# Turned maxima in another bank, and a new order of VectorE's work in the attention stage

## The diff under test

The turned maxima go to bank TAIL instead of MAX + 2, with waits for that bank's other users in place of the waits of the scores by query. TensorE issues the first unit of scores by query of the next half right behind the turned maxima. VectorE makes the split pieces of the entry after next behind the maxima of the next entry instead of ahead of them. The turned queries are evacuated by VectorE for every entry, not for the first alone. Some of TensorE's and ScalarE's other work moves by a place.

```diff
--- before.py
+++ after.py
@@ -1165,12 +1165,6 @@
                                          w.bank(parts_bank(b, n)).bitcast(BF16)[:, 0:8 * T].rearrange("p (h t) -> p h t", h=8),
                                          ACT.Copy).then_inc(S["k_t_done"], 1)
 
-                def evacuate_queries(b, n):
-                    act.wait_ge(S["tr_ps"], turned(b, n + 2))
-                    nc.scalar.activation(q_t[b][:, 8 * n:8 * n + 8, :],
-                                         w.bank(PREP).bitcast(BF16)[:, 0:8 * T].rearrange("p (h t) -> p h t", h=8),
-                                         ACT.Copy).then_inc(S["q_t_done"], 1)
-
                 def later_queries(b, place, halves=slice(0, 2), parts=2):
                     act.wait_ge(S["q_t_done"], 2 * b + halves.stop)
                     act.wait_ge(S["max_ps"], max(NU * (b - 1), 0))
@@ -1235,32 +1229,25 @@
                 exp(0, 0)
                 exp(0, 1)
                 evacuate_keys(1, 1)
-                exp(0, 2)
-                exp(0, 3)
-                evacuate_queries(1, 0)
-                exp(0, 4)
-                evacuate_queries(1, 1)
-                exp(0, 5)
+                for i in range(2, 7):
+                    exp(0, i)
                 later_queries(1, 2)
                 later_queries(1, 1)
-                exp(0, 6)
                 first_part(w, act, 2)
                 for i in range(7, 10):
                     exp(0, i)
                 evacuate_values(w, act, 2)
                 exp(0, 10)
                 exp(0, 11)
+                evacuate_keys(2, 0)
                 exp(0, 12)
-                evacuate_keys(2, 0)
 
                 for b in TURNS:
                     evacuate_keys(b + 1, 1)
                     exp(b - 1, 13)
-                    evacuate_queries(b + 1, 0)
                     exp(b - 1, 14)
                     exp(b - 1, 15)
                     exp(b, 0)
-                    evacuate_queries(b + 1, 1)
                     at(b - 2, evacuate_o_n)
                     exp(b, 1)
                     evacuate_o(b - 1)
@@ -1270,10 +1257,11 @@
                     later_queries(b + 1, 1)
                     exp(b, 4)
                     at(b + 2, lambda n: first_part(w, act, n))
-                    exp(b, 5)
+                    for i in range(5, 9):
+                        exp(b, i)
                     at(b + 2, lambda n: evacuate_values(w, act, n))
-                    for i in range(6, 11):
-                        exp(b, i)
+                    exp(b, 9)
+                    exp(b, 10)
                     at(b + 2, evacuate_keys, 0)
                     exp(b, 11)
                     exp(b, 12)
@@ -1331,12 +1319,11 @@
 
                 def place_maxima(b, half):
                     dve.wait_ge(S["neg_ps"], 2 * b + half + 1)
-                    got = w.bank(MAX + 2).bitcast(BF16)[ROWS:ROWS_MAX, 0:T]
+                    got = w.bank(TAIL).bitcast(BF16)[ROWS:ROWS_MAX, 0:T]
                     nc.vector.tensor_copy(q_t[b][ROWS:ROWS_MAX, 8 * half:8 * half + 8, :],
                                           got.unsqueeze(1).broadcast_to([H, 8, T])).then_inc(S["neg_done"], 1)
 
-                def evacuate_first_queries(n):
-                    b = 0
+                def evacuate_queries(b, n):
                     dve.wait_ge(S["tr_ps"], turned(b, n + 2))
                     nc.vector.tensor_copy(q_t[b][:, 8 * n:8 * n + 8, :],
                                           w.bank(parts_bank(b, n + 2)).bitcast(BF16)[:, 0:8 * T]
@@ -1483,8 +1470,8 @@
                                                        in1=w.x_res[:, b, :], op0=ALU.mult, op1=ALU.add).then_inc(S4["res"], 1)
 
                 prepare()
-                evacuate_first_queries(0)
-                evacuate_first_queries(1)
+                evacuate_queries(0, 0)
+                evacuate_queries(0, 1)
                 maximum(0, 0)
                 second_part(w, dve, chain, 1)
                 maximum(0, 1)
@@ -1494,7 +1481,9 @@
                 query_parts(w, dve, 1)
                 maximum(0, 3)
                 maximum(0, 4)
+                evacuate_queries(1, 0)
                 maximum(0, 5)
+                evacuate_queries(1, 1)
                 place_maxima(0, 1)
                 maximum(1, 0)
                 second_part(w, dve, chain, 2)
@@ -1505,21 +1494,23 @@
 
                 for b in TURNS:
                     place_maxima(b, 0)
+                    evacuate_queries(b + 1, 0)
                     maximum(b, 3)
+                    evacuate_queries(b + 1, 1)
                     maximum(b, 4)
                     at(b - 2, add)
                     maximum(b, 5)
+                    place_maxima(b, 1)
+                    maximum(b + 1, 0)
                     if b + 2 < B:
                         second_part(w, dve, chain, b + 2)
-                    place_maxima(b, 1)
+                    maximum(b + 1, 1)
                     if b + 2 < B:
                         key_parts(w, dve, b + 2)
-                    maximum(b + 1, 0)
+                    weigh(b - 1)
+                    maximum(b + 1, 2)
                     if b + 2 < B:
                         query_parts(w, dve, b + 2)
-                    maximum(b + 1, 1)
-                    weigh(b - 1)
-                    maximum(b + 1, 2)
 
                 place_maxima(B - 1, 0)
                 column_squares()
@@ -1600,9 +1591,6 @@
                     if unit == 0:
                         pe.wait_ge(w.k_in[b], 48 if b < K_EARLY else 64)
                         pe.wait_ge(S["keys_padded"], max(b - K_EARLY + 1, 0))
-                        pe.wait_ge(S["neg_done"], 2 * b)
-                    if unit == 3:
-                        pe.wait_ge(S["neg_done"], 2 * b + 1)
                     pe.wait_ge(S["max_done"], NU * b + unit)
                     for place in range(UNITS[unit + 1] - UNITS[unit]):
                         at, h = slice(place * SLOT, (place + 1) * SLOT), UNITS[unit] + place
@@ -1617,7 +1605,9 @@
                     else:
                         pe.wait_ge(S["max_done"], NU * (b + 1))
                     pe.wait_ge(S["neg_done"], 2 * b + half)
-                    nc.tensor.transpose(w.bank(MAX + 2).bitcast(BF16)[:, 0:T], neg_max[half][:, :, 0], ident16[:])\
+                    pe.wait_ge(S["v_done"], min(b + 2, B))
+                    pe.wait_ge(S["added"], max(b - 1 if half else b - 2, 0))
+                    nc.tensor.transpose(w.bank(TAIL).bitcast(BF16)[:, 0:T], neg_max[half][:, :, 0], ident16[:])\
                         .then_inc(S["neg_ps"], 1)
 
                 def scores(b, i):
@@ -1785,8 +1775,8 @@
                 turn_parts(1, 0)
                 w.keep_warm(2, SCORE + 1)
                 turn_maxima(0, 0)
+                scores_by_query(0, 3)
                 scores(0, 0)
-                scores_by_query(0, 3)
                 scores(0, 1)
                 turn_parts(1, 1)
                 scores(0, 2)
@@ -1800,9 +1790,9 @@
                 turn_maxima(0, 1)
                 scores(0, 6)
                 query_key_half(2, 0)
+                scores_by_query(1, 0)
                 query_key_half(2, 1)
                 scores(0, 7)
-                scores_by_query(1, 0)
                 outputs(0, 0)
                 scores(0, 8)
                 tokens_values(2)
@@ -1810,22 +1800,22 @@
                 scores_by_query(1, 1)
                 scores(0, 10)
                 scores(0, 11)
+                scores_by_query(1, 2)
+                turn_parts(2, 0)
                 outputs(0, 1)
-                turn_parts(2, 0)
-                scores_by_query(1, 2)
 
                 for b in TURNS:
                     scores(b - 1, 12)
+                    outputs(b - 1, 2)
                     turn_parts(b + 1, 1)
-                    outputs(b - 1, 2)
                     turn_maxima(b, 0)
+                    scores_by_query(b, 3)
                     scores(b - 1, 13)
                     turn_parts(b + 1, 2)
                     scores(b - 1, 14)
-                    scores_by_query(b, 3)
                     scores(b - 1, 15)
+                    scores(b, 0)
                     at(b - 2, turn_weighed)
-                    scores(b, 0)
                     turn_parts(b + 1, 3)
                     outputs(b - 1, 3)
                     scores(b, 1)
@@ -1839,15 +1829,15 @@
                     at(b + 2, query_key_half, 1)
                     scores(b, 5)
                     turn_maxima(b, 1)
+                    scores_by_query(b + 1, 0)
                     scores(b, 6)
-                    at(b + 2, tokens_values)
-                    scores_by_query(b + 1, 0)
                     scores(b, 7)
                     outputs(b, 0)
                     scores(b, 8)
-                    turn_outputs(b - 1)
+                    at(b + 2, tokens_values)
                     scores(b, 9)
                     scores_by_query(b + 1, 1)
+                    turn_outputs(b - 1)
                     scores(b, 10)
```

## The computation

```python
H, D = 16, 256 // 16                     # 112 queries; 375 context keys + 112 own keys
qkv = (x @ w_qkv.T).reshape(B, N, 3, H, D).transpose(2, 0, 3, 1, 4)
k = concatenate([extra_k, k], axis=2)    # 487 keys
v = concatenate([extra_v, v], axis=2)
attn = softmax(einsum('bhnd,bhmd->bhnm', q * scale, k))
out = einsum('bhnm,bhmd->bhnd', attn, v)
x = x + gate * (out @ w_proj.T + b_proj)
```

## Where the time went without the edit

| | before |
|---|---|
| median of 3 runs | 264.66 us (262.32 to 264.86) |
| the profiled execution's own time | 262.74 us |
| its span on the slowest core | 259.2 us |
| TensorE busy with matmuls | 228.8 us, 88% of the span |
| VectorE busy | 179.5 us, 69% |
| ScalarE busy | 117.7 us, 45% |
| GpSimd busy | 19.3 us, 7% |
| mean granted TensorE clock of the eight cores | 0.974 to 0.981 |
| reductions to maxima, L1328 | 24, 36.3 us busy, 15.9 us idle before them |
| exponentials, L1199 | 64, 33.8 us busy, 26.3 us idle before them |

### Profiler output for the unedited kernel

How to read it: one execution, slowest core, us unless ns; L and a number is a source line. 1 busy time by engine, 2 the same in 40 slices (tenths; PEclk the granted TensorE clock), 3 DMA queues, 4 the chain that set the end, 5 groups by cost and what they waited for, 6 DMA issues and landing times.

```text
span 259.2 us, 5262 instructions; the slowest of 8 cores (256.4 to 259.2 us)
## 1 busy us (share of the span) xinstructions
PE 228.8 (88%) x2080; PEld 173.4 (67%) x2080; DVE 179.5 (69%) x426; ACT 117.7 (45%) x241; POOL 19.3 (7%) x44
## 2 busy tenths in 40 slices
PE   6989999999999899988876969899799699889891
PEld 2564888999999799854434547466466478659670
DVE  5858449776988968948397673695749831577845
ACT  6391620734213550445646747859736446402300
POOL 5000000000000000000110100101000150016011
PEclk9999999999999999999999997999869999999998
DMA  6999996976699999930299980000000000000101
GB/s 134 294 332 330 334 337 223 333 228 243 171 337 297 329 228 222 212 119 0 55 169 333 141 139 4 1 3 5 0 3 0 3 3 0 0 3 1 35 0 35
DMA packets 18009, 36.51 MB, mean 141 GB/s; under 512 B 1937, under 2 KB 13698, under 8 KB 15554
## 3 DMA queue, kind: packets, MB, share of 16 engines
q1 hardware_dynamic: 17834, 36.06, 50.6%
q10 hardware_dynamic: 152, 0.13, 0.2%
HBM read 33.03 MB, written 2.77 MB: 138 GB/s over the span
## 4 chain that ended last, share of the span: by engine, by line
PE 23%; DVE 19%; issue 4%; ACT 3%; POOL 1%; POOLq 0%; DVEq 0%; ACTq 0%
DVE s_neg_max L1328 7%; PE banks L1653 5%; PE banks L1738 3%; PE banks L1637 3%; PE banks L1771 2%; PE banks L1610 2%; PE banks L1586 2%; PE banks L137 2%; DVE s_q_t L1335 1%; PE banks L170 1%; DVE s_rest L204 1%; PE banks L1761 1%; ACT s_prob L1199 1%; PE banks L1678 1%; ACT s_q_t L1170 1%
## 5 line engine op out<-in xcount | busy, mean ns | idle before, releaser
L893 PEld LDWEIGHTS banks<-s_gate_sel,s_tw 128*128 128x128 f32 x416 | 48.2, 192 | 1.4 <-issue 1.0
L893 PE MATMUL banks<-s_gate_sel,s_tw 128*128 128x64 f32 x416 | 48.2, 273 | 0.0
L1328 DVE TENSOR_REDUCE s_neg_max<-banks 112x3 bf16<-112x1464 f32 (+1 forms) x24 | 36.3, 1514 | 15.9 <-PE banks L1610 15.6
L1199 ACT ACTIVATE s_prob<-banks 128x448 f32<-128x448 f32 x64 | 33.8, 544 | 26.3 <-PE banks L1637 25.8
L137 PE MATMUL banks<-zeros 128*128 128x512 bf16 x128 | 38.2, 402 | 2.9 <-DVE zeros L386 1.2
L710 DVE SCALAR_TENSOR_TENSOR s_m_dve<-s_tw,s_gate,s_m_dve 128x256 f32<-128x256 f32 x84 | 35.2, 477 | 1.5 <-PE banks L936 1.1
L815 ACT ACTIVATE s_act_t<-banks,s_bias 128x112 f32<-128x112 f32 x32 | 8.7, 356 | 49.5 <-PE banks L924 37.9
L137 PEld LDWEIGHTS banks<-zeros 128*128 128x128 bf16 x128 | 12.5, 102 | 17.4 <-issue 7.3
L1637 PEld LDWEIGHTS banks<-s_q_t,s_k_t 112*128 112x128 bf16 x256 | 18.1, 102 | 8.4 <-issue 4.0
L1637 PE MATMUL banks<-s_q_t,s_k_t 112*128 112x112 bf16 x256 | 23.6, 220 | 0.0
L729 DVE TENSOR_TENSOR s_m<-banks,s_base 128x512 f32<-128x512 f32 x26 | 17.8, 684 | 0.7 <-PE banks L893 0.7
(11 more groups left out here) (243 smaller groups left out, 324.2 us busy)
## 6 DMA issues: line engine op xcount, KB each, us to landing
s_tw<-in_tw SPq DMA_DIRECT2D x16, 1024.0 KB, 11.9
k_parts<-s_k_split SPq DMA_DIRECT2D x4, 564.0 KB, 11.2
s_k_t<-k_parts SPq DMA_DIRECT2D x4, 564.0 KB, 15.5
s_base<-in_w_t SPq DMA_DIRECT2D x16, 128.0 KB, 13.0
s_v<-in_ctx_v SPq DMA_DIRECT2D x4, 408.0 KB, 15.0
s_k_raw<-in_ctx_k SPq DMA_DIRECT2D x4, 376.0 KB, 11.5
s_k_t<-k_parts SPq DMA_DIRECT2D x4, 376.0 KB, 13.9
s_weights<-in_weights SPq DMA_DIRECT2D x1, 1024.0 KB, 15.0
```

Source lines behind the costliest of these rows:

```text
L893: last = nc.tensor.matmul(w.bank(n % RING)[:, u * B * ER:(u + 1) * B * ER], tile(u), sel, start=True, stop=True)
L1199: nc.scalar.activation(prob[t % 2][:, c, :], w.bank(SCORE + n % SRING, P, TILE), ACT.Exp, scale=DH ** -0.5).then_inc(S["exp_done"], 1)
L1328: nc.vector.tensor_reduce(neg_max[half][:, ROWS + first:ROWS + end, 0], w.banks[0:T, MAX:MAX + end - first, 0:NKEY], AX.X, ALU.max, negate ...
```

## Forecast, written ahead of the run

No engine was full; a loop of TensorE and VectorE (maximum, placing, next scores by query) set the batch's length. Terms -3.9, +1.2 and -0.5 summed to -3.2 us; it predicted 261.5 us, range 258.0 to 265.3.

## On the chip

The edit cost 0.69% of the run time.

| | before | after |
|---|---|---|
| median of 20 runs each | 262.88 us | 264.8 us |
| ratio to before | | 1.0069, 95% interval 1.0045 to 1.0093 |
| span of the profiled execution's slowest core | 259.2 us | 262.5 us |
| mean span of a core over the timed runs | 258.17 us | 259.26 us |
| mean over the runs of the slowest core's span | 260.36 us | 262.01 us |

The kernel became slower by 0.7%, about 1.8 us, where 3.2 us less had been forecast. The last three rows take 31 runs of before, made beside the first four experiments, and 16 runs of after; 22 runs of before beside the last two experiments give 258.02 and 259.74 us.

What follows compares the result with a forecast made beforehand.

Steps and rivals of the forecast that it cites:

- the placing and the pieces leave the loop: -3.9 us: Attention loop of TensorE and VectorE: taking out the placing, and once the split pieces, saves 0.9, 1.2 and 1.8 us.
- the place where it counted 0.64 + 0.24 us: At 185 us, the placing (0.64) and the 0.24 us behind it were to leave the loop.
- The part of that step that counted 1.2 us where split pieces and placing follow each other: At 166 us, 2.1 us from pieces to scores by query; 1.2 counted as saved, TensorE having other scores ready meanwhile.
- VectorE's six added evacuations: +1.2 us: Six evacuations at 0.62 us on VectorE, 3.7 us in three batches; a third counted as loss, since VectorE has free time.
- The step on the clock, -0.5 us: Between 185 and 205 us, mean clock 0.83 lost 3.4 us of work; shorter waits were to bring back 0.5 us.
- The strongest way to the other side: Query evacuations ahead of maxima 3 and 4 put 3.7 us in the loop: about 267.5 us; slower by over 1%: 0.13.
- That the last stage stays as it was: The last stage was to begin 3.2 us earlier and be otherwise as before.

Runs made afterwards that it cites:

- the first four experiments: Changed kernel with TensorE's old order (ratio to before 1.0037); its TensorE order and bank alone (1.0018); turned queries on ScalarE again (1.0023); split pieces ahead again (1.0037).
- the last two experiments: Kernel before with only bank TAIL and VectorE's query evacuations (ratio to before 0.9995); changed kernel with one line of TensorE's order put back (1.0004).

## Afterwards

### Why the prediction was wrong

The prediction was 3.2 us faster; the kernel became 1.8 us slower, ratio 1.0069 (1.0045 to 1.0093). A stretch, below, is the time from one turning of maxima to the next on a core whose TensorE ran at 2.4 GHz throughout it, and the attention is the time from the first turned pieces to the last turned maxima. On such a core it took 74.0 us before and 75.4 us after.

**The main cause** is one move on TensorE that the prediction did not weigh: a group of outputs, 0.9 us of ready work, went from behind a set of turned key pieces to ahead of it. ScalarE needs 0.92 us to evacuate that set before the next may be turned into the same bank. With the outputs in between, this was covered; without them TensorE waits 0.40 us at its next turned pieces, once in each of the two middle entries. With that single line put back the ratio to before was 1.0004 (0.998 to 1.0028), the stretches between the two turned maxima of entries 1 and 2 fell from 9.1 and 9.7 us to 8.6 and 9.2 (before: 8.6 and 9.0), and the attention from 75.4 to 74.2 us. The timed difference, 0.65% or 1.7 us, is more than these 1.2 us; the rest lies within the intervals or in how far the slowest core falls behind, which no run separated. The average core gained 0.7 us by that line, each kernel taken against the runs of before beside it; the two were not timed side by side.

**The rest of TensorE's new order** costs about as much again in the same two stretches, which the gain of the evacuations below hides: they took 8.1 and 8.6 us with the old order, the new bank and the queries on VectorE. A wait of 0.53 us for an exponential, in both entries, is gone there. Which move makes it was not tested.

**The step "the placing and the pieces leave the loop: -3.9 us"** is the step of the sum that failed. The mechanism was there and its worth was not. The scores by query do follow the turned maxima at once. But on a core at 2.4 GHz the trace before shows TensorE idle for the placing for 0.72, 1.23 and 0.40 us in the first three entries, 2.35 us in all, where the prediction counted 3.9; at the place where it counted 0.64 + 0.24 us, 0.40 us were idle, since TensorE had other scores ready. The stretches where it helped gained 0.3 and 0.5 us. What came last without the placing was close behind: TensorE then waited 1.45 us for key pieces where it had waited 1.23 us for the placing. The run with only the other bank and VectorE's evacuations shows it too: the wait for the placing, 1.94 us, appeared at the values, which share the new bank, and the attention came out at 73.4 us, 0.6 us less than before.

**The part of that step that counted 1.2 us where split pieces and placing follow each other** came out with the other sign: that stretch took 10.5 us instead of 10.0. TensorE needs the key pieces at a fixed place of its order, and when VectorE made them behind two maxima it waited 1.45 us there. With the pieces ahead again, all else as changed, the stretch took 10.1 us.

**The step "VectorE's six added evacuations: +1.2 us"** had the wrong sign as well, as far as stretches show it. With the turned queries back on ScalarE, the two stretches between the turned maxima of an entry grew by 0.4 us each, and the average core took 259.58 us against 259.26. The timed ratio of that kernel, 1.0023 (0.9986 to 1.006), leans the other way and overlaps that of the changed one, so the timing does not confirm the gain. On VectorE the evacuations stood in idle time, and ScalarE's exponentials, for which TensorE waits, came earlier: that wait was 0.92 us with the queries on ScalarE and 0.53 us without. The time of one was read rightly (0.62 us against 0.91). The Trainium skill, page "VectorE: DVE Perf Modes", section "The TRN2 errata — SBUF-src ops pay a fixed extra latency per instruction", gives 120 + FD/Accel cycles at 0.96 GHz for VectorE from PSUM and 172 + FD/Accel at 1.2 GHz for ScalarE; with 896 elements, VectorE's two a cycle and ScalarE's one, that is an estimate of 0.59 and 0.89 us, and the traces' 0.62 and 0.91 come near it.

**The step on the clock, -0.5 us.** The granted clock of 0.83 that it rested on was one core's: TensorE ran at 1.2 GHz from 185.9 to 192.8 us on the slowest core before, and the stretch there took 10.4 us; it took 7.8 us on the other seven. On average the granted clock did rise, from 0.980 to 0.984. It did not help the metric enough, for that is the slowest of eight cores: in the profiled run of after, core 5 stayed at 2.4 GHz through the attention and core 1 did not, and they ended at 256.7 and 262.5 us.

**The strongest way to the other side** was named as the query evacuations standing ahead of the maxima, with 267.5 us. The direction came true, the reason did not: with all of them on VectorE and TensorE's order as before, the ratio was 0.9995 (0.9968 to 1.0023).

**That the last stage stays as it was** held: 19.5 to 19.7 us from the last turned maxima to the first turned mask, in both.

Left open: the stretch to the first turned maxima of entry 1 took 13.0 us after and 12.6 before, but varies by about as much among such cores of one kernel. In it TensorE waits 1.17 us ahead of the first scores by query of entry 1 in the changed kernel, for something that the trace does not name. Whether the earlier place of these scores costs anything is not known.

TensorE took its matmuls in program order: in the changed kernel it waited 0.40 us until 176.92 us for the bank of the turned pieces, and the matmuls on zeros that stand next in the program, and write another bank, started at 177.31 us, not in the gap. The Trainium skill, page "TensorE: Matmul & The Clock Gate", section "The mechanism", states it so ("strict FIFO, no reordering" for matmuls), and the traces agree.

### What to carry to other kernels

When work is moved forward in one engine's program order, look not only at what the moved work waits for but at what its old neighbours were covering: here 0.9 us of ready work between two users of one bank hid 0.92 us of another engine's evacuation, and moving it cost 0.5 us each time. A link in the chain is worth only the distance to the next wait behind it: read first how long the engine stood idle for it, here 2.35 us where 3.9 had been counted, and try each gain with the other engines' orders held. Compare the repeated stretches of all cores at one clock, where 0.4 us can be read that a timed ratio does not show. Such stretches leave out what the clock does, and in two of six kernels here they and the timed ratio pointed different ways, so give both. A bank that frees one consumer is shared with others; list them and say who waits now.

### What the runs showed of the hardware that was not expected

Cores with the same program and the same shapes differ in when TensorE runs at 1.2 GHz. Windows of the changed kernel for its cores 1 and 5, between 127 and 215 us:

```profile
core 1: us, PE busy (x) PEld busy (x) DVE busy (x) ACT busy (x) POOL busy (x), PEclk, DMA share, GB/s
127.00:150.00 23.00, 17.91 (x137) 9.26 (x138) 16.79 (x24) 11.21 (x19) 2.31 (x6) 0.85 0.95 188
150.00:180.00 30.00, 26.13 (x406) 16.89 (x405) 19.79 (x29) 17.25 (x32) 0.72 (x1) 0.95 0.22 39
180.00:215.00 35.00, 31.08 (x429) 22.19 (x431) 26.14 (x51) 19.93 (x40) 5.53 (x9) 0.90 0.01 1
...
core 5: us, PE busy (x) PEld busy (x) DVE busy (x) ACT busy (x) POOL busy (x), PEclk, DMA share, GB/s
127.00:150.00 23.00, 17.12 (x172) 9.47 (x169) 17.72 (x23) 12.63 (x22) 2.30 (x6) 1.00 1.01 207
150.00:180.00 30.00, 25.19 (x406) 16.84 (x404) 21.23 (x31) 18.36 (x34) 0.72 (x1) 1.00 0.13 24
180.00:215.00 35.00, 30.77 (x476) 22.39 (x473) 24.06 (x49) 19.24 (x40) 5.87 (x9) 1.00 0.01 2
```

Core 1 began the attention 1.1 us later than core 5 and ended it 5.7 us later; the attention took it 80.0 us against 75.4. Over the timed runs 18% of the changed kernel's cores took 262 us or more, before 1.6%. With the one line put back none of 80 did; of the cores of before timed beside it, on another chip than the 1.6%, 0.6% did. Why the 1.2 GHz stretches gather on single cores of the changed kernel was not tested.
